# A graph layer on one core: the first phase reordered, and h transposed by DMA inside SBUF

## The edit

The steps of the first phase are set anew (statistics nine steps ahead, sums, high forms and low forms two, three and four steps behind), and the order within a step differs on ScalarE, GpSimd and VectorE. The rings have other lengths: two tiles of `hf`, three of `hT`, three of `gt`. The factors of the layer norm are worked out for two batches at a time after the first two. SyncE issues one DMA transpose a tile, of the 128 x 1024 fp16 values of both parts of h, from `forms` to `hT` (where the eight 128 x 128 blocks lie in the order row group, part, column half); TensorE's transposes, their PSUM buffers and ScalarE's copy are gone. `take_g` is one operation of 128 x 512, `right_sums` three. VectorE prepares two chunks of adj inside the first phase and not one. In `combine` of the second phase some operations are arranged otherwise.

```diff
-    STATS, NORM, RELU, HIGH, LOW, TRANS, EVAC, SPLIT = 7, 5, 4, 3, 3, 1, -1, -2
+    HB = 2
+    TB = 3
+    GB = 3
+    STATS, RELU, HIGH, LOW, EVAC, SUMS, TOP, REST = 9, 4, 3, 3, -1, -2, -3, -4
+    GROUPS = [(0, 1), (1, 2)] + [(b, b + 2) for b in range(2, NB, 2)]
+    NORM_AT = {2 * b1 - STATS: g for g, (b0, b1) in enumerate(GROUPS)}
-    FILL_AT = 28
+    FILL_AT = {29: 0, 33: 1}
...
 (combine)
-            step(4, eng.tensor_tensor(cb[:, 5:7], cb[:, 4:5].broadcast_to([P, 2, H]), pc[:, M5:M7 + 1, 0:H], ALU.add))
-            step(5, eng.tensor_tensor(cb[:, 1:3], cb[:, 5:7], pc[:, M3:M4 + 1, 0:H], ALU.add))
-            eng.tensor_tensor(cb[:, 3], cb[:, 6], pc[:, M5, 0:H], ALU.add).then_inc(combined, 1)
+            step(4, eng.tensor_tensor(cb[:, 5], cb[:, 4], pc[:, M7, 0:H], ALU.add))
+            step(5, eng.tensor_tensor(cb[:, 1:4:2], cb[:, 4:6], pc[:, M5:M5 + 1, 0:H].broadcast_to([P, 2, H]),
+                                      ALU.subtract))
+            eng.tensor_tensor(cb[:, 1:3], cb[:, 1:6:4], pc[:, M3:M4 + 1, 0:H], ALU.add).then_inc(combined, 1)
...
 (SyncE)
+            def transpose_h(j):
+                sp.wait_ge(h_ready, j + 1)
+                after(sp, gz_done, j + 1 - TB)
+                sp.dma_start_transpose(hT[:, j % TB], hp[:, j].rearrange("p u f -> p (u f)"))\
+                  .then_inc(hT_in[j % TB], 16)
...
-            for b in range(NB):
-                store_z(b)
-                if 0 <= b - 1 and b - 1 + XR < NB:
-                    load_x(b - 1 + XR)
+            for s in STEPS:
+                if 0 <= s + LOW < NQ:
+                    transpose_h(s + LOW)
+                j = s + EVAC
+                if 0 <= j < NQ and j % 2 == 1:
+                    store_z(j // 2)
+                    if 0 <= j // 2 - 1 and j // 2 - 1 + XR < NB:
+                        load_x(j // 2 - 1 + XR)
...
 (GpSimd)
-                step(pool.tensor_tensor(g[:, T3 + 1], g[:, B22 + 1], g[:, 0], ALU.subtract))
-                step(pool.tensor_tensor(g[:, T2 + 1], g[:, T3 + 1], g[:, B11 + 1], ALU.add))
-                step(pool.tensor_tensor(g[:, T4 + 1], g[:, B21 + 1], g[:, T2 + 1], ALU.subtract))
-                pool.tensor_tensor(g[:, T1 + 1], g[:, 0], g[:, B11 + 1], ALU.subtract).then_inc(t_ready, 1)
+                step(pool.tensor_tensor(g[:, T1 + 1:T3 + 2:T3 - T1], g[:, B11 + 1:B22 + 2:B22 - B11],
+                                        g[:, 0:1].broadcast_to([P, 2, H]), ALU.subtract))
+                step(pool.tensor_tensor(g[:, T2 + 1], g[:, B22 + 1], g[:, T1 + 1], ALU.add))
+                pool.tensor_tensor(g[:, T4 + 1], g[:, B21 + 1], g[:, T2 + 1], ALU.subtract).then_inc(t_ready, 1)
...
             for s in STEPS:
-                if 0 <= s + EVAC < NQ:
-                    right_sums(s + EVAC)
                 if 0 <= s + LOW < NQ:
                     low_part(s + LOW)
-                if (s + NORM) % 2 == 0 and 0 <= s + NORM < NQ:
-                    norm_scale((s + NORM) // 2)
+                if s in NORM_AT:
+                    norm_scale(NORM_AT[s])
+                if 0 <= s + SUMS < NQ:
+                    right_sums(s + SUMS)
...
 (ScalarE)
-                after(act, h_ready, j - 3)
+                after(act, h_ready, j + 1 - HB)
...
-            def copy_hT(j):
-                act.wait_ge(hT_done, j + 1)
-                after(act, gz_done, j - 1)
-                nc.scalar.activation(hT[:, j % 2], p_t[j % 2][:, :, :, :, :], ACT.Copy).then_inc(hT_ready, 1)
...
-                after(act, form_ready, j - 1)
-                dst = gt[:, j % 2].rearrange("p s f -> p (s f)")
-                for u in range(2):
-                    last = nc.scalar.activation(dst[:, 5 * u * H:5 * u * H + FO], p_gz[j % 2][:, u, 0:FO], ACT.Copy,
-                                                scale=DOWN / SCALE)
-                last.then_inc(g_out, 1)
+                after(act, form_ready, j + 1 - GB)
+                nc.scalar.activation(gt[:, j % GB, 0:6].rearrange("p (u s) f -> p u (s f)", u=2)[:, :, 0:FO], p_gz[j % 2][:, :, 0:FO], ACT.Copy,
+                                     scale=DOWN / SCALE).then_inc(g_out, 1)
...
             for s in STEPS:
-                if (s + NORM) % 2 == 0 and 0 <= s + NORM < NQ:
-                    sqrt_var((s + NORM) // 2)
-                if 0 <= s + EVAC < NQ:
-                    take_g(s + EVAC)
-                if 0 <= s + TRANS < NQ:
-                    copy_hT(s + TRANS)
+                if s in NORM_AT:
+                    sqrt_var(NORM_AT[s])
                 if 0 <= s + RELU < NQ:
                     relu(s + RELU)
...
-                if 0 <= s + SPLIT < NQ:
-                    high_forms(s + SPLIT)
+                if 0 <= s + TOP < NQ:
+                    high_forms(s + TOP)
+                if 0 <= s + EVAC < NQ:
+                    take_g(s + EVAC)
...
 (VectorE)
-                if (s + NORM) % 2 == 0 and 0 <= s + NORM < NQ:
-                    recip_std((s + NORM) // 2)
+                if s in NORM_AT:
+                    recip_std(NORM_AT[s])
+                if 0 <= s + REST < NQ:
+                    low_forms(s + REST)
                 if 0 <= s + STATS < NQ:
                     norm_stats(s + STATS)
-                if 0 <= s + SPLIT < NQ:
-                    low_forms(s + SPLIT)
-                if s == FILL_AT:
-                    dve.wait_ge(w_ready, 1)
-                    chunk(0, 0, 0)
+                if s in FILL_AT:
+                    dve.wait_ge(w_ready if FILL_AT[s] == 0 else gz_done, 1 if FILL_AT[s] == 0 else NQ)
+                    chunk(0, FILL_AT[s], 0)
...
 (TensorE)
-            def transpose_h(j):
-
-                pe.wait_ge(h_ready, j + 1)
-                after(pe, hT_ready, j - 1)
-                for u in range(2):
-                    for c in range(FC):
-                        for part in range(2):
-                            last = nc.tensor.transpose(
-                                p_t[j % 2][:, u, c, part, :],
-                                hp[:, j, u, part * F + c * P:part * F + (c + 1) * P], ident[:, :])
-                last.then_inc(hT_done, 1)
-
             def weigh(j):
 
-                pe.wait_ge(hT_ready, j + 1)
+                pe.wait_ge(hT_in[j % TB], 16 * (j // TB + 1))
                 after(pe, g_out, j - 1)
                 after(pe, z_done, j - 1)
```

More of the change, by code:

```diff
@@ L33, in graph_layer_kernel @@
     PITCH = 2 * H + 2
-    STATS, NORM, RELU, HIGH, LOW, TRANS, EVAC, SPLIT = 7, 5, 4, 3, 3, 1, -1, -2
-    STEPS = range(-STATS, NQ - SPLIT)
+    HB = 2
+    TB = 3
+    GB = 3
+    STATS, RELU, HIGH, LOW, EVAC, SUMS, TOP, REST = 9, 4, 3, 3, -1, -2, -3, -4
+    STEPS = range(-STATS, NQ - REST)
+    GROUPS = [(0, 1), (1, 2)] + [(b, b + 2) for b in range(2, NB, 2)]
+    NORM_AT = {2 * b1 - STATS: g for g, (b0, b1) in enumerate(GROUPS)}
+    GROUP_OF = [g for g, (b0, b1) in enumerate(GROUPS) for b in range(b0, b1)]
     LOAD_AT = {8: 0, 27: 1}
-    FILL_AT = 28
+    FILL_AT = {29: 0, 33: 1}
     assert Q == 4 and F == 256 and FO == 256 and F * SCALE ** 2 < 65504 ** 2 and NB == 16 and NP == 32
@@ L43, in graph_layer_kernel @@
     S3 = A21
-    B11, T3, T2, T4, B22, B21, T1 = range(7)
+    B11, T1, B22, B21, T3, T2, T4 = range(7)
+    B12 = -1
+    HP = 780
     M1, M2, M6, M5, M7, M3, M4 = range(7)
@@ L80, in graph_layer_kernel @@
         stats = sb("stats", [P, 2, XB, 6], fp32)
-        r1 = sb("r1", [P, NB, XB], fp32)
         xb = [stage[:, 1 + r // 4].rearrange("p n c -> p (n c)").bitcast(fp32)
               .rearrange("p (r u e f) -> p r u e f", r=4, u=2, e=2)[:, r % 4] for r in range(XR)]
[L85 to L96, removed]
+        w_ring = ring[:, 0].rearrange("p s c -> p (s c)").bitcast(fp32)
+        wsb = w_ring[:, 0:4 * F].rearrange("p (c s f) -> p c s f", c=FC, s=2)
+        ones = w_ring[:, 4 * F:4 * F + P]
+        spread = w_ring[:, 4 * F + P:4 * F + 2 * P]
+        h_ring = ring[:, 1].rearrange("p s c -> p (s c)").bitcast(fp32)
+        hf = h_ring[:, 0:2 * HB * F].rearrange("p (n u f) -> p n u f", n=HB, u=2)
+        hT = h_ring[:, 4 * F:10 * F].bitcast(fp16).rearrange("p (n m k) -> p n m k", n=TB, k=P)
+        wparts = h_ring[:, 10 * F:14 * F].bitcast(fp16).rearrange("p (a c f) -> p a c f", a=2, c=FC)
+        gt = work[:, 0:8 * GB * H].rearrange("p (n s f) -> p n s f", n=GB, s=8)
+        small = work[:, 8 * GB * H:28 * H].rearrange("p (n b i) -> p n b i", n=8, b=NB)
+        _, var, mneg, std, r0, rs, nb, r1 = [small[:, n] for n in range(8)]
+        hp = forms[:, :, :, :].rearrange("p t s f -> p t (s f)")[:, :, HP:HP + 4 * F]\
+            .rearrange("p t (u f) -> p t u f", u=2)
         pc = work[:, 0:7 * 257].rearrange("p (s f) -> p s f", s=7)
@@ L106, in graph_layer_kernel @@
         acc_c = ps("acc_c", [P, 512], fp32)
-        p_t = [ps(f"p_t{i}", [P, 2, FC, 2, P], fp16) for i in range(2)]
         p_max = ps("p_max", [P, 512], fp32)
@@ L135, in graph_layer_kernel @@
         h_ready = sem("h_ready")
-        hT_done = sem("hT_done")
```

(87 more changed lines are left out.)

## The program it belongs to

```python
h = jnp.maximum(_layernorm(x, axis=-1), 0.0)       # x is 8192 x 256, fp32
a = adj.astype(x.dtype)                            # 8192 x 8192, 0 or 1, int32
deg = jnp.sum(a, axis=1, keepdims=True)
x1 = a @ h / deg
n_x = jnp.concatenate([x1, h], axis=1)
out = x + n_x @ weight + bias                      # weight is 512 x 256
```

## Where the time went without the edit

| | |
|---|---|
| time, median of 3 runs | 994.19 us (993.07 to 994.56) |
| the profiled execution: time, and span | 994.68 us, 993.0 us |
| first product of the second phase on the chain that ended last | at 198.10 us |
| busy in 125 to 150 us (of 25) | PE 16.54, VectorE 15.78, ScalarE 15.82, GpSimd 16.99 |
| DMA share in the same stretch | 0.16 |
| busy in 250 to 990 us (of 740) | PE 734.69, VectorE 662.95 |
| `high_part`, `low_part`, one of the four operations of `right_sums`, 60 to 190 us | 0.411, 1.162, about 0.454 us each |
| load of x, 128 KB: issue to landing | 3.0 us |

### Profiler output for the unedited kernel

The page is one execution under the profiler, slowest core; times in us unless marked ns, Lnnn a source line. Parts: engine busy times, 40 slices in busy tenths (PEclk is TensorE's granted clock), DMA queues, the critical chain, the costliest instruction groups (busy, mean ns, idle before and its releaser), DMA issues.

```text
span 993.0 us, 20654 instructions
## 1 busy us (share of the span) xinstructions
PE 912.2 (92%) x7810; PEld 758.3 (76%) x7810; DVE 831.4 (84%) x1040; ACT 188.1 (19%) x370; POOL 515.1 (52%) x740
## 2 busy tenths in 40 slices
PE   3775766599999999999999999999999999999996
PEld 1332333288888888888888888888888888888885
DVE  5666664589998989989898889888999889889995
ACT  4656656410100100000000000000000000000000
POOL 4687767544454454554555554544554555555430
PEclk9989889799999999999999999999999999999998
DMA  6255311699999999999999999999999999999931
GB/s 196 65 123 139 111 52 43 130 196 220 204 202 197 190 185 202 191 196 193 192 186 199 193 193 192 192 187 190 192 200 191 195 193 187 197 193 196 189 74 32
DMA packets 93142, 168.73 MB, mean 170 GB/s; under 512 B 10304, under 2 KB 11200, under 8 KB 93120
## 3 DMA queue, kind: packets, MB, share of 16 engines
q0 software_dynamic: 69632, 134.23, 74.5%
q1 hardware_dynamic: 23488, 34.23, 12.0%
HBM read 285.87 MB, written 16.78 MB: 305 GB/s over the span
## 4 chain that ended last, share of the span: by engine, by line
PE 80%; ACT 9%; DVE 8%; issue 1%; POOL 1%; DMA 0%; SPq 0%; DVEq 0%; ACTq 0%; POOLq 0%
PE acc_a L581 45%; PE acc_b L581 23%; PE acc_c L581 11%; DVE forms L435 4%; ACT work L346 3%; ACT work L339 3%; ACT forms L361 3%; DVE stage L430 2%; ACT ring L354 1%; PE acc_a L571 1%; DMA ring<-in_L_gnn_weight_dram 0%; POOL forms L263 0%; SPq L192 0%; DVE ring L482 0%; DVE wmax L440 0%
## 5 line engine op out<-in xcount | busy, mean ns | idle before, releaser
L581 PE MATMUL acc_a<-forms,ring 128*128 128x256 f16 x4096 | 489.8, 273 | 3.5 <-ACT ring L354 3.5
L581 PEld LDWEIGHTS acc_a<-forms,ring 128*128 128x128 f16 x4096 | 400.4, 98 | 52.0 <-ACT ring L354 4.0
L278 POOL DMA_DIRECT2D stage<-in_adj_dram x256 | 148.9, 583 | 248.0 <-DVE ring L477 224.3
L581 PE MATMUL acc_b<-forms,ring 128*128 128x257 f16 (+1 forms) x2048 | 267.0, 273 | 0.0
L581 PEld LDWEIGHTS acc_b<-forms,ring 128*128 128x128 f16 x2048 | 200.1, 98 | 25.0
L477 DVE STREAM_TRANSPOSE ring<-stage 128x1024 uint32<-128x1024 uint32 x128 | 155.7, 1217 | 34.1 <-PE acc_c L581 34.1
L482 DVE TENSOR_TENSOR ring<-ring 128x2048 f16<-128x2048 f16 x128 | 165.6, 1294 | 4.4
L381 ACT ACTIVATE work<-acc_a 128x512 f32<-128x512 f32 x64 | 38.3, 598 | 674.2 <-PE acc_a L581 674.2
L474 DVE STREAM_TRANSPOSE ring<-stage 128x1024 uint32<-128x1024 uint32 x128 | 158.4, 1237 | 1.3 <-DVE ring L485 0.4
L581 PE MATMUL acc_c<-forms,ring 128*128 128x257 f16 x1024 | 133.8, 273 | 0.0
L485 DVE TENSOR_TENSOR ring<-ring 128x1024 f16<-128x1024 f16 x128 | 114.4, 894 | 4.4
(11 more groups left out here) (64 smaller groups left out, 507.5 us busy)
## 6 DMA issues: line engine op xcount, KB each, us to landing
stage<-in_adj_dram POOLq DMA_DIRECT2D x256, 512.0 KB, 8.9
stage<-in_x_dram SPq DMA_DIRECT2D x64, 128.0 KB, 3.0
out_dram<-stage SPq DMA_DIRECT2D x64, 128.0 KB, 2.1
work<-out_dram SPq DMA_DIRECT2D x128, 64.0 KB, 2.1
out_dram<-work SPq DMA_DIRECT2D x128, 64.0 KB, 1.7
ring<-in_L_gnn_weight_dram SPq DMA_DIRECT2D x2, 128.0 KB, 2.7
ring<-in_L_gnn_weight_dram SPq DMA_DIRECT2D x1, 256.0 KB, 4.4
biasb<-in_L_gnn_bias_dram SPq DMA_DIRECT2D x1, 128.0 KB, 3.4
```

The costliest lines, as they stand in the source:

```text
L278: pool.dma_start(stage[K * q:K * q + K, slot], adj_v[p, y, q]).then_inc(staged[slot], 16)
L581: last = nc.tensor.matmul(acc[to], ring_e[:, b, left, w, :, e], forms[:, 2 * (8 * y + w0 + w) + e, right, 0:width], start=(fresh and c == ...
```

## Measured

The kernel now needs 2.8% less time.

| | before | after |
|---|---|---|
| time, median | 994.17 us (993.07 to 994.56) | 965.67 us (965.18 to 967.22) |
| the profiled execution's span | 993.0 us | 964.0 us |
| first and last product of the first phase start | 19.83, 191.85 us | 22.86, 162.03 us |
| first product of the second phase starts | 198.10 us | 169.01 us |

The ratio is 0.9718, with a 95% interval of 0.9701 to 0.9735: 28.5 us faster.

A forecast was written before the change was run, and what follows sets the result against it. A two-tile first-phase loop was taken as the bound: its terms sum to 10.1 us, 5.0 a tile (4.6 at full clock), giving back 15 to 30 us less about 3 us of start; 980 us, range 963 to 1035.

The forecast's parts named there:

- 15 to 30: First phase: us expected back over 30 tiles from the shorter pace of 4.6 to 5.0 us a tile.
- the old loop: First phase, VectorE and ScalarE: z, g, hT copy, relus, high forms, low forms, next z; 5.6 us a tile, would open.
- The loop of two tiles: First phase after the change: z through product and hand-overs, two PSUM buffers; 10.1 us, 5.0 a tile, 4.6 at full clock.
- the twelve products: TensorE's link in the two-tile loop: 2.6 to 4.5 us, mean 3.6, from 0.29 us a matmul.
- some 14 us: First phase: time three hT buffers leave each 256 KB DMA transpose, about three tiles.
- SyncE's issues would fit: First phase: SyncE issues transposes between stores and loads taking about 1.8 us per four, within 5 us a tile.
- The later start: Start of first phase: first DMA transpose must land before the first product, costing about 3 us more.
- The slower side: First phase: transposes served singly at 7 us, 32 tiles take 224 us, kernel about 1040 us; slower by over 0.2%: 0.34.

## Afterwards

### Why the prediction was right, and what of it was not

The forecast was 980 us, likely faster, with 963 to 1035 us as the range. The kernel went from 994.17 to 965.67 us. The direction and the range held, close to the lower end; the gain is twice the one forecast, 28.5 us and not 14. That it fell inside the range is partly luck: the new order gave more than I reckoned, about 42 us of pace and not 15 to 30, and the DMA transposes beside loads of adj, which I had not priced, took back 12 together with their later start.

**The main cause** is the rearranged first phase, not the DMA transposes. With all of the change but the DMA transposes, TensorE still transposing, the kernel took 953.65 us, 40.4 us less than before; with the DMA transposes alone it took 1000.05 us, 6 us more. Together they gave 965.67 us, so in the new order the DMA transposes cost 12 us. How much of the 40.4 us is the order of steps itself was not tested, since that kernel also has less work for GpSimd. The four sums took 4 x 0.454 = 1.8 us a tile and three take 0.72 + 0.46 + 0.46 = 1.6; the layer-norm factors took 1.9 us for two tiles and now take 2.4 us for four. That is, as an estimate, 0.5 us a tile less, on the engine that is now the fullest.

**That the old loop would open: right.** I said that z, g, the copy, relu, high and low forms followed each other at 5.6 us a tile, and that moving low forms back opens this. With the new order and TensorE's transposes the pace, the mean time from product to product, was 4.18 us with the copy still there. The reason I gave the copy a part in it was wrong: with only the copy and the eight transposes taken out of the old order, the chain from relu to relu was 11.23 us for two tiles, as long as before. A second loop through GpSimd's sums, low part and layer-norm factors stood behind; it is that long because VectorE's low forms and GpSimd's low part took 2.0 us each there, beside an operation of the other engine, and not 1.4 and 1.1.

**The loop of two tiles, 4.6 to 5.0 us a tile: wrong, and the term that was mis-sized.** Of z, high part, low part, sums, high forms, g, product and hand-overs I made one loop of 10.1 us. I let the high forms of a step wait for the sums of the same step, and g, and so the next product, wait behind them. The constants say otherwise: in step s GpSimd makes the sums of tile s-2 and ScalarE the high forms of tile s-3, whose sums are a step old. I also took 3.6 us for the twelve products, at mixed clocks (twelve times the 0.29 us that I gave is 3.5); most took 2.75 us in the new kernel. Measured with TensorE's transposes: 4.18 us a tile, 1.4 less than before over 31 intervals, 42.3 us. What sets it, by the traces, is GpSimd, busy 23.4 of 25 us, with its waits for VectorE. When the high part of h went from VectorE to ScalarE in the kernel with DMA transposes and the loads moved, GpSimd's busy time for eight tiles stayed (31.1 and 30.9 us), its idle time fell from 3.2 to 2.1 us, and the kernel took 948.89 us and not 955.28. Its load alone does not decide: with two of its three sums on VectorE it was busy 15.9 of 25 us and the kernel took 14.6 us more, since the move closed a loop between the two engines.

**The DMA transpose, "some 14 us" of room for each: too much room, enough in steady state, and missed where the loads are.** With the loads of adj moved aside, a transpose was issued 5.6 to 9.9 us before its product started (tiles 9 to 28), since it can't be issued before the low part is made. A transpose landed in 3.2 us at the median. The same kernel without any transpose had a pace of 4.16 us, and with them 4.19. But beside the four 512 KB loads of adj a transpose took 11.7 to 12.9 us, longer than its room: products started up to 9.5 us apart. That SyncE's issues would fit was right where no transpose was late: even at the first of these waits the transpose was issued at 64.09 us, 0.8 us after its low part ended. Behind it the next issue of a transpose held SyncE for 7.8 us and not 1.2. I had the loads before me and did not set them beside the transposes. Moving the second load behind the last transpose brought 965.7 to 960.6 us, issuing the first in quarters 955.3 us; the same two moves with TensorE's transposes changed 0.4 us.

**The later start, about 3 us: right.** The first product started at 22.86 us and not at 19.83.

**The slower side**, 7 us for each transpose: it did not come; only those beside the loads of adj were so slow.

The sum as it was: order 42.3 us of pace gained; DMA transposes 9.5 lost again in pace, about 2.3 at the start and 1.4 at the end against the same order with TensorE; 29.1 us net in the two traces (198.10 - 169.01).

**Still open:** what held the kernels with two sums on VectorE and the high part on ScalarE at 949 us. Transposes landed in up to 9.2 us there even with adj in 256 KB pieces, while the DMA engines were full; whether the x loads or the adj pieces are to blame was not told apart. In a stretch almost without such waits four tiles still took 4.11 us each, VectorE busy 14.8 of 16.4 us; with TensorE's transposes this kernel was not run.

### What to carry to other kernels

Before crediting a gain to the operation that is taken off a loop, look for the next loop of the same length: here taking the copy of 1.03 us a tile off ScalarE gained nothing in the old order (1000.05 against 994.07 us) and nothing in the new one (955.28 against 953.26 us, with the loads moved). Read from the step constants which tile each engine works on, and only then draw the loop. Before moving work off the fullest engine, ask whether the other engine waits for it: two sums moved from GpSimd to VectorE cost 14.6 us. A DMA on the way of a pipeline is priced by the largest transfer that can stand beside it, not by its own landing time: put bulk loads where no such DMA is in flight, or cut them.

### What the runs showed of the hardware

A DMA transpose of 128 x 1024 fp16 from SBUF to SBUF takes about 1056 packets under 512 bytes, by estimate 1.5 us of all 16 DMA engines, and 3.2 us to land; beside 2 MB of loads it took up to 12.9 us, in the old order 14.6.

An operation of VectorE with two inputs in SBUF and one of GpSimd did not share time here: one waited. In the kernel with two sums moved, low forms ran on VectorE from 101.96 to 103.05 us; GpSimd's low part began at 102.13 and ended at 104.07, 1.02 us after low forms ended, and it takes 1.09 us by itself. The Trainium skill, "SBUF — State Buffer", Who interferes with whom, says that a VectorE instruction with two inputs in SBUF contends with a GpSimd instruction that reads SBUF, that the lock is exclusive, and that the order of issue decides which of them is blocked. The trace agrees: of the 1.94 us about 0.9 are the wait and 1.0 the work. Not every VectorE operation does this. In the kernel with the high part on ScalarE as well, two batch-norm statistics of one input each ran from 58.26 to 59.01 us, and GpSimd's low part beside them, from 58.27 us on, took its 1.09 us.

After a gap TensorE's products were slow: in the changed kernel, from the second product on, twelve took 4.2 to 5.0 us after seven of the eight waits of 2.5 us and more, and 2.75 us at full clock. The granted clock was 0.67 to 0.84 in the stretches around the late transposes, so part of each was at the lower of its two levels.
